# Splitting the keys' product into 16-bit parts and moving two inverse roots to GpSimd, in an eight-core transformer kernel

## The chip, the cores and the metric

The kernel runs on eight cores of one Trainium2 chip. Each core takes four of the 32 sequences, and the cores exchange nothing. The metric is the device time of the slowest core in microseconds (us). A core has TensorE (PE in the profile, its weight loads PEld), VectorE (DVE), ScalarE (ACT), GpSimd (POOL) and SyncE (SP), which here only issues loads and stores.

## The reference, cut to what matters

For x of 32 sequences of 128 tokens by 128 features, and a context of the same shape, four blocks add to x, each behind a normalisation of its own (called norm 1 to 4 here):

```python
x = x + read_top32(norm(x), ctx)          # one head, softmax over the 32 best scores
x = x + relu_ffn(norm(x))                 # 64 scalars, each through 16 hinges
x = x + tanh(gate) * cross_attention(norm(x) * gamma + beta, ctx)   # 16 heads of 64
x = x + moe(norm(x))                      # 8 experts of 512, gelu, best 2 by softmax
# in cross_attention: kv = ctx @ w_kv; k, v = split(kv)   (both 1024 wide)
# norm(x) = (x - mean) / sqrt(var + 1e-5); norm 3 and its own normalisation are one step, with
# the scale 1 + 1e-5 and the addend 1e-10 under the root
```

## The kernel before

The program is written engine by engine: each engine runs its own list of instructions in order, and semaphores hold the lists together. The four sequences (j) are worked on in two pairs (p). What the change touches, by the names and lines of the kernel:

- **Loads.** SyncE issues x, the weights of the first block, the context (`ctxT`), `wk` and a few others at once (lines 241 to 247). Behind the second mask of the first block (line 253) it issues expert 0, `wv`, experts 1 and 2, `wq`, experts 3 to 5, `wo` and the rest.
- **Fills.** The keys and values of the third block depend on the context alone, so TensorE makes them as filler between the steps of blocks 1 and 2 (`fill`, lines 391 to 408): fills 0 to 7 are the eight chunks of keys (line 405, fp32, 512 columns), 8 to 15 the values (line 408). ScalarE copies each out of one of two PSUM banks (`copy_fill`, line 750), and fill f waits for copy f - 2. Their places are written out by hand in both lists: fills 4 and 5 ahead of the second pair's transposed masks, 6 ahead of its `attend`, 7 to 9 ahead of norm 2's first turn, 10 between its turns (`turn_x`), 11 behind the hinge products, 12 to 14 ahead of norm 3's first turn, 15 behind it.
- **First block.** VectorE finds the 32 best scores (`choose`, lines 1000 to 1026: `max`, `match_replace`, and a masked exponential `maskedA`, which waits for ScalarE's `exps_a`). TensorE transposes the mask, ScalarE copies it, TensorE multiplies (`attend`), VectorE updates x (`update_a`, line 1037).
- **Norms.** VectorE makes mean and variance (`moments`, `aggregate`). In norms 1 to 3 ScalarE takes the square root (`deviation`, line 747), VectorE inverts it and applies it (`apply`, line 976). For that ScalarE loads the table of the root before norm 2 and that of the exponential again behind norm 3 (`table`, line 742). In norm 4 GpSimd raises the variance to the power -0.5 instead (`invert`, lines 286 to 292).
- **Second block.** Ten hinges run as ScalarE activations (line 843) and TensorE products with the diagonals `diag`, six on VectorE (lines 1058 to 1075).
- **Third block.** ScalarE's and VectorE's copies of the queries, then sixteen half units u: scores, maxima, exponentials (`exps`, line 873), GpSimd's normalisation (line 373), transposes, values, projection.
- **Expert weights.** TensorE multiplies the experts in three 16-bit products: a high part, and the rest as a low part. The parts of each 128x512 weight are made by GpSimd in six steps (`split_steps`, lines 306 to 323: two scalings, two casts to the high part, two subtractions for the low part). For experts 1 and 3 ScalarE makes the high parts (`upper_w1`, `upper_w2`). GpSimd splits experts 0 to 4 between its other work, and puts the steps of the last three (from `E_L` = 5) one by one behind the normalisations:

```python
            for u in range(2 * UNITS):
                ...
                pool.tensor_tensor(pv, pv, prec[:, u % 4, :].unsqueeze(2).to_broadcast([P, 4, P]),
                                   ALU.mult).then_inc(c_norm, 1)
                if u != 11:
                    next(last, None)
            for _ in last:
                pass
            invert(1)
```

- **Fourth block.** VectorE makes the gates (`gap`, `gates`, lines 1248 to 1276) and, for each of sixteen steps s (eight experts, two pairs), the low part of the hidden layer (`split_h`, line 1215), which the second-layer products (lines 643 to 645) wait for. Its list begins `gap(0)`, `split_h(0)`, `gates(0)`, `split_h(1)`. TensorE's list has the first layers two steps ahead, and the transposed gates (line 667) ahead of the second layer of step 1.

Of the kernel before, what the change touches and what calls it, by code (L numbers as in the profile page):

```python
# [26 lines left out]
P = 128  # L27
# [16 lines left out]
LN_EPS = 1e-5  # L44
W1SCALE = 256
# [33 lines left out]
def build(nc, t, out):  # L79
    with ExitStack() as ctx:  # L80
# [31 lines left out]
        eps = sb("eps", [P, 2])  # L112
# [45 lines left out]
        w2lo = sb("w2lo", [P, E, HID], F16)  # L158
        xhi = sb("xhi", [P, N], F16)
# [26 lines left out]
        def pair(a, p):  # L186
# [15 lines left out]
            "ld_x", "ld_ctx", "ld_wa", "ld_wa2", "ld_rows", "ld_cols", "ld_b2e", "ld_wk", "ld_wv", "ld_wq", "ld_wo"))  # L202
        ld_e = [sem(f"ld_e{e}") for e in range(E)]
# [28 lines left out]
        E_A, E_L = 1, 5  # L232
# [7 lines left out]
        def _(sp):  # L240
# [32 lines left out]
        def _(pool):  # L273
            own = Own(pool, pool_own)
            own.did(pool.memset(power[:, :], -0.5))
            pool.memset(eps[:, 0:1], LN_EPS)
            pool.memset(eps[:, 1:2], LN_EPS * LN_EPS).then_inc(eps_ok, 1)
            pool.wait_ge(ld_wa, 16)
            pool.wait_ge(ld_cols, 16)
            pool.wait_ge(b_bias, 1)  # L280
            pool.tensor_tensor(diag[:, :, :], ident.unsqueeze(1).to_broadcast([P, PE_H, P]),
                               cols[:, C_W2:C_W2 + PE_H].unsqueeze(2).to_broadcast([P, PE_H, P]),
                               ALU.mult).then_inc(b_diag, 1)


            def invert(p):

                s = slice(JP * p, JP * (p + 1))
                pool.wait_ge(var_d, p + 1)
                own.did(pool.tensor_scalar(var[:, s], mv[:, s, 1], 1.0, LN_EPS, ALU.mult, ALU.add))  # L290
                own.after()
                pool.tensor_tensor(rstd[:, s], var[:, s], power[:, :], ALU.pow).then_inc(rstd_d, 1)
# [7 lines left out]
            def lower(e, one, two):  # L300
                own.after(one)
                pool.tensor_tensor(w1lo[:, e, :], w1raw[:, e, :], w1hi[:, e, :], ALU.subtract)
                own.after(two)
                pool.tensor_tensor(w2lo[:, e, :], w2raw[:, e, :], w2hi[:, e, :], ALU.subtract).then_inc(e_split, 1)

            def split_steps(e):
                pool.wait_ge(ld_e[e], 32)
                one = scale_w1(e)
# [3 lines left out]
                own.after(one)  # L312
                three = own.did(pool.tensor_scalar(w1hi[:, e, :], w1raw[:, e, :], 1.0, 0.0, ALU.mult, ALU.add))
                yield
                own.after(two)
# [5 lines left out]
                own.after(four)  # L321
# [33 lines left out]
            one = scale_w1(3)  # L355
            two = scale_w2(3)
# [4 lines left out]
            lower(3, one, two)  # L361
            split_expert(4)
            last = split_last()
            for u in range(2 * UNITS):
# [4 lines left out]
                if u == 12:  # L369
                    invert(0)  # L370
# [8 lines left out]
            invert(1)  # L379
# [979 lines left out]
```

## Time and profile before

| | |
|---|---|
| median of 3 runs | 134.54 us (134.44 to 134.64) |
| the profiled execution | 134.51 us, span of its slowest core 132.7 us (core 4) |
| spans of the eight cores | 132.1 to 132.7 us, granted clock 0.999 to 1.000 |
| busy on core 4 | PE 124.2, ACT 103.5, DVE 91.2, POOL 59.7 us |
| table loads on ACT | 5 of 1.28 us |

The span is the time from the first to the last instruction of a core; the execution's own time has about 1.8 us around it. A row of a timeline has the start and the duration in us, the engine, the line, the operation, what it writes and reads, and in brackets the idle time ahead of it with the engine that ended it. The chain of work is followed back from the last instruction to whatever released each one. POOL's spans are rough.

### The profile page before, as it was taken

How to read it: one execution, taken by the hardware profiler on the slowest of the kernel's cores; microseconds unless marked ns; L12 is line 12 of the kernel's file. 1: busy time of each engine (PE TensorE's matmuls, PEld its weight loads, DVE VectorE, ACT ScalarE, POOL GpSimd, SP SyncE). 2: the span in 40 equal slices, each digit the busy share in tenths (PEclk: the TensorE clock that was granted, in tenths of full speed). 3: DMA queues.
4: the chain of work that ended last, by engine and by line, in shares of the span. 5: the costliest groups of instructions: out<-in, count | busy, mean ns of one | idle time of the engine just before them, and what ended most of it. 6: DMA issues, size and time to landing. Idle time of an engine off the chain costs nothing.

```text
span 132.7 us, 3230 instructions; the slowest of 8 cores (132.1 to 132.7 us)
## 1 busy us (share of the span) xinstructions
PE 124.2 (94%) x1150; PEld 94.7 (71%) x1150; DVE 91.2 (69%) x285; ACT 103.5 (78%) x294; POOL 59.7 (45%) x77
## 2 busy tenths in 40 slices
PE   6998989979999999889999969999999999999992
PEld 2364534346436677768888848999899999989992
DVE  0729995669563698757768886487657896656783
ACT  4158996889489583977888984899979999988950
POOL 1051509679918996999797979101100000000000
PEclk9999999999999999999999999999999999999999
DMA  4870299999300000000000000000000000100001
GB/s 111 159 279 2 39 280 341 298 306 344 143 0 0 0 0 0 7 0 2 5 2 0 5 0 0 0 5 0 0 5 0 5 2 0 40 7 0 5 0 40
DMA packets 4352, 8.07 MB, mean 61 GB/s; under 512 B 616, under 2 KB 1392, under 8 KB 4336
## 3 DMA queue, kind: packets, MB, share of 16 engines
q1 hardware_dynamic: 4336, 7.86, 19.8%
q8 instruction: 9, 0.15, 0.5%
q14 instruction: 7, 0.06, 0.1%
HBM read 7.60 MB, written 0.26 MB: 59 GB/s over the span
## 4 chain that ended last, share of the span: by engine, by line
PE 70%; POOL 12%; DVE 6%; ACT 6%; issue 4%; DVEq 0%; POOLq 0%; ACTq 0%
POOL pr L373 7%; PE ps L643 6%; PE ps L645 5%; PE ps L644 5%; PE ps L599 5%; PE ps L600 5%; PE ps L601 5%; PE ps L413 4%; PE ps L408 4%; PE ps L593 4%; PE ps L493 4%; PE ps L576 3%; PE ps L562 3%; PE ps L520 3%; PE ps L551 3%
## 5 line engine op out<-in xcount | busy, mean ns | idle before, releaser
L873 ACT ACTIVATE pr<-ps,nmax 128x128 f32<-128x128 f32 x64 | 22.6, 373 | 6.1 <-DVE nmax L1104 6.1
L922 ACT ACTIVATE kT<-ps,cols_sb 128x256 f32<-128x256 f32 x44 | 17.2, 474 | 2.3 <-PE ps L601 2.0
L373 POOL TENSOR_TENSOR pr<-pr,prec 128x512 f32<-128x512 f32 x16 | 16.6, 1038 | 3.8 <-DVE prec L1112 3.7
L601 PE MATMUL ps<-xhi,w1lo 128*128 128x256 f16 x64 | 17.4, 273 | 0.0
L600 PE MATMUL ps<-xlo,w1hi 128*128 128x256 f16 x64 | 17.4, 272 | 0.0
L599 PE MATMUL ps<-xhi,w1hi 128*128 128x256 f16 x64 | 17.4, 272 | 0.0
L1215 DVE TENSOR_TENSOR kT<-kT 128x1024 f16<-128x1024 f32 x10 | 12.2, 1225 | 6.3 <-ACT kT L936 6.3
L643 PE MATMUL ps<-w2hi,kT 128*128 128x128 f16 x88 | 15.3, 219 | 0.1
L645 PE MATMUL ps<-w2hi,kT 128*128 128x128 f16 x88 | 15.3, 219 | 0.0
L644 PE MATMUL ps<-w2lo,kT 128*128 128x128 f16 x88 | 15.3, 219 | 0.0
L1104 DVE TENSOR_REDUCE nmax<-ps 128x4 f32<-128x512 f32 x16 | 10.8, 677 | 5.7 <-PE ps L551 5.7
L1119 DVE COPY pts<-ps 128x512 f32<-128x512 f32 x16 | 11.0, 685 | 4.6 <-PE ps L562 4.6
L873 ACT ACTIVATION_READ_ACCUMULATOR pr<-ps,nmax 128x1 f32 x64 | 13.6, 213 | 0.0
L936 ACT ACTIVATE kT<-kT 128x1024 f16<-128x1024 f32 x11 | 11.6, 1057 | 0.7
L562 PE MATMUL ps<-wa_sb,pr 128*128 128x128 f32 x64 | 10.2, 282 | 1.9 <-POOL pr L373 1.9
L562 PEld LDWEIGHTS ps<-wa_sb,pr 128*128 128x128 f32 x64 | 7.0, 141 | 4.3 <-POOL pr L373 3.6
L551 PE MATMUL ps<-kT,qT 64*128 64x128 f32 x128 | 9.3, 285 | 0.0
L551 PEld LDWEIGHTS ps<-kT,qT 64*128 64x128 f32 x128 | 7.8, 187 | 1.8 <-issue 1.5
L643 PEld LDWEIGHTS ps<-w2hi,kT 128*128 128x128 f16 x88 | 8.7, 99 | 0.5 <-issue 0.3
L1231 DVE SCALAR_TENSOR_TENSOR vA<-ps,gw,vA 128x128 f32<-128x128 f32 x28 | 8.5, 344 | 0.7 <-PE ps L645 0.7
L1215 DVE TENSOR_TENSOR vC<-vC 128x1024 f16<-128x1024 f32 x5 | 6.1, 1224 | 4.2 <-ACT vC L936 4.2
L405 PE MATMUL ps<-ctxT_sb,wk_sb 128*128 128x512 f32 x16 | 8.2, 606 | 0.7 <-ACT kT L753 0.7
(148 smaller groups left out, 326.4 us busy)
## 6 DMA issues: line engine op xcount, KB each, us to landing
w1raw<-w SPq DMA_DIRECT2D x8, 256.0 KB, 7.6
w2raw<-w SPq DMA_DIRECT2D x8, 256.0 KB, 8.1
wk_sb<-wk SPq DMA_DIRECT2D x1, 512.0 KB, 6.7
wv_sb<-wv SPq DMA_DIRECT2D x1, 512.0 KB, 5.4
wq_sb<-wq SPq DMA_DIRECT2D x1, 512.0 KB, 7.8
wo_sb<-wo SPq DMA_DIRECT2D x1, 512.0 KB, 11.0
wa_sb<-wa SPq DMA_DIRECT2D x2, 192.0 KB, 4.9
rows_sb<-rows SPq DMA_DIRECT2D x1, 320.0 KB, 7.0
```

Of the source, the lines that this page charges most:

```text
L373: pool.tensor_tensor(pv, pv, prec[:, u % 4, :].unsqueeze(2).to_broadcast([P, 4, P]), ALU.mult).then_inc(c_norm, 1)
L551: ins = pe.matmul(blk(bank(2 * (n % 2) + e), a), qT[r, 4 * g + a, P * j:P * (j + 1)], kT[r, 4 * g + a, P * j:P * (j + 1)], start=True, sto ...
L562: ins = pe.transpose(blk(bank(PT[u % 2]), a), blk(pr[:, u % 4, :], a), ident)
L599: pe.matmul(dst, wh, ah, start=True, stop=False)
L600: pe.matmul(dst, wh, al, start=False, stop=False)
L601: return pe.matmul(dst, wl, ah, start=False, stop=True)
L643: pe.matmul(result(s, i), hh, w2hi[:, e, w], start=(c == 0), stop=False)
L644: pe.matmul(result(s, i), hh, w2lo[:, e, w], start=False, stop=False)
L645: ins = pe.matmul(result(s, i), hl, w2hi[:, e, w], start=False, stop=(c == HC - 1))
L873: ins = act.activation(blk(pr[:, u % 4, :], a), blk(bank(u % 4), a), ACT.Exp, scale=-1.0, bias=nmax[:, u % 4, a:a + 1], accum_out=psums[:, ...
L922: act.activation(hid[s % 3][:, c, :], bank(L1[c])[:, 0:HALF], ACT.Gelu, scale=1.0 / W1SCALE, bias=cols[:, C_MB1 + k:C_MB1 + k + 1]).then_i ...
L1215: dve.tensor_tensor(hlo[s % 3], hid[s % 3], hhi[s % 3], ALU.subtract).then_inc(d_hlo, 1)
```

## The change

The keys are made as three 16-bit products. GpSimd scales `wk` by 256 and splits it in two halves, the first thing it does; the parts lie where the last two experts' parts come later, so those two wait for the last fill. VectorE splits the context ahead of `choose`. The inverse roots of norms 2 and 3 become `invert` on GpSimd, and the two table loads between norms 1 and 4 in ScalarE's list go (the one for the gelu stays). GpSimd makes `diag` and the second block's bias later, splits experts 0 and 1 behind norm 2 and expert 2 behind norm 3, and takes experts 3 to 7 into the slots between normalisations; ScalarE makes the high parts of experts 1, 2 and 3. `wv` is loaded ahead of expert 0, fill 10 moves behind the hinge products and fill 11 behind the second block's output products.

```diff
+        EARLY = slice(E - 2, E)
+        wkhi, wklo = [w[:, EARLY, :].rearrange("p e n -> p (e n)") for w in (w1hi, w1lo)]
+        spare = oT[:, 0].rearrange("p c n -> p (c n)").bitcast(F16)
+        ctxhi, ctxlo = spare[:, 0:N], spare[:, N:2 * N]
...
-        E_A, E_L = 1, 5
+        E_A, E_L = 2, 3
...
             sp.wait_ge(a_p, JP)
+            sp.dma_start(wv[:, :], t["wv"]).then_inc(ld_wv, 16)
             load_expert(0)
-            sp.dma_start(wv[:, :], t["wv"]).then_inc(ld_wv, 16)
...
-            pool.wait_ge(b_bias, 1)
-            pool.tensor_tensor(diag[:, :, :], ident.unsqueeze(1).to_broadcast([P, PE_H, P]),
-                               cols[:, C_W2:C_W2 + PE_H].unsqueeze(2).to_broadcast([P, PE_H, P]),
-                               ALU.mult).then_inc(b_diag, 1)
...
-            def invert(p):
...
+            def split_kv(w, hi, lo, mark, halves=(0, 1)):
+                for half in halves:
+                    part = slice(N * half, N * (half + 1))
+                    own.did(pool.tensor_scalar(w[:, part], w[:, part], float(WKVSCALE), 0.0, ALU.mult, ALU.add))
+                    own.after()
+                    own.did(pool.tensor_scalar(hi[:, part], w[:, part], 1.0, 0.0, ALU.mult, ALU.add))
+                    own.after()
+                    pool.tensor_tensor(lo[:, part], w[:, part], hi[:, part], ALU.subtract).then_inc(mark, 1)
+            pool.wait_ge(ld_wk, 16)
+            split_kv(wk, wkhi, wklo, wk_split)
+            def invert(n, p, scale=1.0, add=LN_EPS):
...
-                pool.wait_ge(var_d, p + 1)
-                own.did(pool.tensor_scalar(var[:, s], mv[:, s, 1], 1.0, LN_EPS, ALU.mult, ALU.add))
+                pool.wait_ge(var_d, 2 * (n - 1) + p + 1)
+                own.did(pool.tensor_scalar(var[:, s], mv[:, s, 1], scale, add, ALU.mult, ALU.add))
                 own.after()
                 pool.tensor_tensor(rstd[:, s], var[:, s], power[:, :], ALU.pow).then_inc(rstd_d, 1)
...
-            def lower(e, one, two):
...
+            MADE = (1, 2, 3)
...
+                if e in MADE:
+                    pool.wait_ge(e_hi, 2 * MADE.index(e) + 2)
...
-                own.after(one)
-                three = own.did(pool.tensor_scalar(w1hi[:, e, :], w1raw[:, e, :], 1.0, 0.0, ALU.mult, ALU.add))
-                yield
-                own.after(two)
-                four = own.did(pool.tensor_scalar(w2hi[:, e, :], w2raw[:, e, :], 1.0, 0.0, ALU.mult, ALU.add))
-                yield
-                own.after(three)
...
+                if e in MADE:
+                    own.after(one)
+                else:
+                    own.after(one)
+                    three = own.did(pool.tensor_scalar(w1hi[:, e, :], w1raw[:, e, :], 1.0, 0.0, ALU.mult, ALU.add))
+                    yield
+                    own.after(two)
+                    four = own.did(pool.tensor_scalar(w2hi[:, e, :], w2raw[:, e, :], 1.0, 0.0, ALU.mult, ALU.add))
+                    yield
+                    own.after(three)
...
                 for e in range(E_L, E):
+                    if e == E - 2:
+                        pool.wait_ge(f_copy, NF)
                     yield from split_steps(e)
...
             add_bias(boA[:, :], J, bias_a)
+            pool.wait_ge(ld_wa, 16)
+            pool.wait_ge(ld_cols, 16)
+            pool.tensor_tensor(diag[:, :, :], ident.unsqueeze(1).to_broadcast([P, PE_H, P]),
+                               cols[:, C_W2:C_W2 + PE_H].unsqueeze(2).to_broadcast([P, PE_H, P]),
+                               ALU.mult).then_inc(b_diag, 1)
+            invert(1, 0)
+            invert(1, 1)
+            add_bias(blk(rows, R_BOUT), 2 * J, bias_b)
             for e in range(E_A):
                 split_expert(e)
-            add_bias(blk(rows, R_BOUT), 2 * J, bias_b)
-            pool.wait_ge(ld_e[1], 32)
-            pool.wait_ge(e_hi, 2)
-            one = scale_w1(1)
-            lower(1, one, scale_w2(1))
-            split_expert(2)
-            pool.wait_ge(ld_e[3], 32)
-            pool.wait_ge(e_hi, 4)
-            one = scale_w1(3)
-            two = scale_w2(3)
+            invert(2, 0, 1.0 + LN_EPS, LN_EPS * LN_EPS)
+            invert(2, 1, 1.0 + LN_EPS, LN_EPS * LN_EPS)
             pool.wait_ge(tg_ok, 1)
             gated = own.did(pool.tensor_scalar(boC[:, :], blk(rows, R_BC), tgate[:, 0:1], 0.0, ALU.mult, ALU.add))
             pool.wait_ge(xn_ok, 3 * J)
-            lower(3, one, two)
-            split_expert(4)
+            for e in range(E_A, E_L):
+                split_expert(e)
             last = split_last()
             for u in range(2 * UNITS):
...
                 if u == 12:
-                    invert(0)
+                    invert(NORM_D, 0)
...
-            invert(1)
+            invert(NORM_D, 1)
...
                 if f == 0:
-                    pe.wait_ge(ld_wk, 16)
+                    pe.wait_ge(ctx_split, 1)
+                if f % (CH // 2) == 0 and f < CH:
+                    pe.wait_ge(wk_split, f // (CH // 2) + 1)
...
                 if f < CH:
-                    pe.matmul(b, blk(wk, f), ctxT[:, :], start=True, stop=True).then_inc(f_mm, 1)
+                    hi, lo = blk(wkhi, f), blk(wklo, f)
+                    pe.matmul(b, hi, ctxhi, start=True, stop=False)
+                    pe.matmul(b, hi, ctxlo, start=False, stop=False)
+                    pe.matmul(b, lo, ctxhi, start=False, stop=True).then_inc(f_mm, 1)
                 else:
-                    j, half = divmod(f - CH, 2)
+                    half, j = divmod(f - CH, J)
...
             turn_x(1, 0, bank(TURN[0]))
-            fill(10)
             turn_x(1, 1, bank(TURN[1]))
...
-            fill(11)
+            fill(10)
...
                 ins.then_inc(b_o, 1)
-            fill(12)
-            fill(13)
-            fill(14)
+            for f in range(11, 15):
+                fill(f)
             turn_x(2, 0, bank(TURN[0]))
             fill(15)
...
-                dst = kT[:, f, :] if f < CH else vC[:, f - CH, :]
-                act.activation(dst, bank(FILL[f % 2]), ACT.Copy).then_inc(f_copy, 1)
+                if f < CH:
+                    dst = kT[:, f, :]
+                else:
+                    half, j = divmod(f - CH, J)
+                    dst = vC[:, 2 * j + half, :]
+                act.activation(dst, bank(FILL[f % 2]), ACT.Copy, scale=1.0 / WKVSCALE if f < CH else 1.0).then_inc(f_copy, 1)
...
-            table(ACT.Sqrt)
             copy_fill(4)
             copy_pa(1)
-            copy_fill(5)
-            deviation(1, 0, 0)
-            copy_fill(6)
-            copy_fill(7)
-            deviation(1, 1, 0)
-            copy_fill(8)
-            copy_fill(9)
+            for f in range(5, 10):
+                copy_fill(f)
             copy_x(1, 0)
             upper_w1(1)
-            copy_fill(10)
             copy_x(1, 1)
             upper_w2(1)
...
-            upper_w1(3)
-            upper_w2(3)
+            copy_fill(10)
+            upper_w1(2)
             copy_fill(11)
+            upper_w2(2)
             copy_fill(12)
-            deviation(2, 0, 1, 1.0 + LN_EPS)
             copy_fill(13)
             copy_fill(14)
             copy_x_c(0)
-            deviation(2, 1, 1, 1.0 + LN_EPS)
             copy_fill(15)
-            table(ACT.Exp)
...
                 copy_q(c)
                 if c == 3:
                     copy_x_c(1)
+            upper_w1(3)
+            upper_w2(3)
             exps(0)
             exps(1)
...
+                if n == 0:
+                    dve.wait_ge(std_ok, p + 1)
                     own.did(dve.reciprocal(rstd[:, s], std[:, s]))
-                    dve.wait_ge(var_ok, 2 * n + p + 1)
-                if n >= 1:
+                    dve.wait_ge(var_ok, p + 1)
+                    own.after()
+                else:
+                    dve.wait_ge(rstd_d, 2 * (n - 1) + p + 1)
+                    dve.wait_ge(var_d, 2 * (n - 1) + p + 1)
+                    own.after()
...
+            dve.wait_ge(ld_ctx, 16)
+            own.did(dve.tensor_scalar(ctxhi, ctxT[:, :], 1.0, None, ALU.mult))
+            own.after()
+            dve.tensor_tensor(ctxlo, ctxT[:, :], ctxhi, ALU.subtract).then_inc(ctx_split, 1)
```

## Rows read from the trace of the kernel before

**Rows 1.** Page, part 4: the chain's shares by engine.
```profile
PE 70%; POOL 12%; DVE 6%; ACT 6%; issue 4%; DVEq 0%; POOLq 0%; ACTq 0%
```

**Rows 2.** The chain in order of time: start, us that count, engine, line.
```profile
11.59 0.86 PE ps L405 x2
...
18.02 1.28 ACT L742
...
20.34 1.39 issue
...
81.91 0.11 PE ps L601
```

**Rows 3.** Timeline of all engines, 0 to 24 us.
```profile
2.57 0.43 SPq L245 DMA_DIRECT2D wk_sb<-wk  x1
...
10.27 0.49 DVE L1010 MAX8 top<-sA 128x8 f32<-128x128 f32 x2 [2.33 <-ACT sA L784]
...
14.20 0.29 DVE L1025 SCALAR_TENSOR_TENSOR maskedA<-work,ps 128x128 f32<-128x128 f32 x1 [0.21 <-ACT ps L806]
...
18.67 0.08 DVE L1025 DVE_READ_ACCUMULATOR maskedA<-work,ps 128x1 f32 x1
```

**Rows 4.** Page, part 6: KB of one load, us from issue to landing.
```profile
wk_sb<-wk SPq DMA_DIRECT2D x1, 512.0 KB, 6.7
```

**Rows 5.** Timeline of GpSimd.
```profile
23.30 1.15 POOL L322 TENSOR_TENSOR w2lo<-w2raw,w2hi 128x512 f16<-128x512 f32 x1
...
28.79 1.15 POOL L302 TENSOR_TENSOR w1lo<-w1raw,w1hi 128x512 f16<-128x512 f32 x1
...
71.91 0.19 POOL L290 TENSOR_SCALAR var<-mv 128x2 f32<-128x2 f32 x1 [0.35 <-DVE mv L955]
72.19 0.71 POOL L292 TENSOR_TENSOR rstd<-var,power 128x2 f32<-128x2 f32 x1
...
75.98 0.62 POOL L295 TENSOR_SCALAR w1raw<-w1raw 128x512 f32<-128x512 f32 x1
...
79.03 1.04 POOL L373 TENSOR_TENSOR pr<-pr,prec 128x512 f32<-128x512 f32 x1
...
82.31 1.16 POOL L322 TENSOR_TENSOR w2lo<-w2raw,w2hi 128x512 f16<-128x512 f32 x1
```

**Rows 6.** Timeline of VectorE, four single instructions.
```profile
23.32 1.22 DVE L976 TENSOR_SCALAR xn<-x_res,mv,rstd 128x128 f32<-128x128 f32 x1
...
29.50 0.47 DVE L1075 SCALAR_TENSOR_TENSOR ownB<-ps,cols_sb,ownB 128x256 f32<-128x256 f32 x1
...
75.16 0.93 DVE L976 TENSOR_SCALAR xn<-x_res,mv,rstd 128x128 f32<-128x128 f32 x1
...
76.02 0.66 DVE L976 TENSOR_SCALAR xn<-x_res,mv,rstd 128x128 f32<-128x128 f32 x1
```

**Rows 7.** Timeline of all engines, 24 to 48 us.
```profile
28.12 4.66 ACT L843 ACTIVATE hidB<-ps,c,cols_sb 128x256 f32<-128x256 f32 x10 [0.65 <-PE ps L486]
...
36.12 0.25 DVE L955 BATCH_NORM_AGGREGATE mv<-stats 128x2 f32<-128x6 f32 x2
...
37.25 0.60 DVE L976 TENSOR_SCALAR xn<-x_res,mv,rstd 128x128 f32<-128x128 f32 x2
...
44.72 0.37 ACT L873 ACTIVATE pr<-ps,nmax 128x128 f32<-128x128 f32 x1 [1.43 <-DVE nmax L1104]
```

**Rows 8.** Timeline of VectorE, the first experts.
```profile
85.09 0.16 DVE L1257 TENSOR_TENSOR gd<-g 128x2 f32<-128x2 f32 x1
...
88.38 1.22 DVE L1215 TENSOR_TENSOR kT<-kT 128x1024 f16<-128x1024 f32 x1 [0.56 <-ACT kT L936]
```

**Rows 9.** Timeline of TensorE there: second layer 0, gates, second layer 1.
```profile
88.83 0.22 PE L643 MATMUL ps<-w2hi,kT 128*128 128x128 f16 x1
...
91.48 0.38 PE L667 MATMUL ps<-wa_sb,gw 128*8 128x128 f32 x2
91.70 0.22 PE L643 MATMUL ps<-w2hi,kT 128*128 128x128 f16 x1
```

More of the change, by code:

```diff
@@ L44 @@
 LN_EPS = 1e-5
+WKVSCALE = 256
 W1SCALE = 256
@@ L311, in split_steps @@
                 yield
-                own.after(one)
-                three = own.did(pool.tensor_scalar(w1hi[:, e, :], w1raw[:, e, :], 1.0, 0.0, ALU.mult, ALU.add))
-                yield
-                own.after(two)
-                four = own.did(pool.tensor_scalar(w2hi[:, e, :], w2raw[:, e, :], 1.0, 0.0, ALU.mult, ALU.add))
-                yield
-                own.after(three)
+                if e in MADE:
[8 more added lines that the diff above has]
+                    own.after(three)
                 pool.tensor_tensor(w1lo[:, e, :], w1raw[:, e, :], w1hi[:, e, :], ALU.subtract)
                 yield
-                own.after(four)
+                if e in MADE:
+                    own.after(two)
+                else:
+                    own.after(four)
                 pool.tensor_tensor(w2lo[:, e, :], w2raw[:, e, :], w2hi[:, e, :], ALU.subtract).then_inc(e_split, 1)
@@ L742, in table, with deviation @@
                 act.activation(scrap[:, 0:1], eps[:, 0:1], func)
-            def deviation(n, p, eps_col, scale=1.0):
+            def deviation(p):
                 js = slice(JP * p, JP * (p + 1))
-                act.wait_ge(var_ok, 2 * n + p + 1)
-                act.activation(std[:, js], mv[:, js, 1], ACT.Sqrt, bias=eps[:, eps_col:eps_col + 1],
-                               scale=scale).then_inc(std_ok, 1)
+                act.wait_ge(var_ok, p + 1)
+                act.activation(std[:, js], mv[:, js, 1], ACT.Sqrt, bias=eps[:, 0:1]).then_inc(std_ok, 1)
             def copy_fill(f):
                 act.wait_ge(f_mm, f + 1)
-                dst = kT[:, f, :] if f < CH else vC[:, f - CH, :]
-                act.activation(dst, bank(FILL[f % 2]), ACT.Copy).then_inc(f_copy, 1)
+                if f < CH:
[4 more added lines that the diff above has]
+                act.activation(dst, bank(FILL[f % 2]), ACT.Copy, scale=1.0 / WKVSCALE if f < CH else 1.0).then_inc(f_copy, 1)
             def copy_x(n, p):
@@ L768, in _ @@
             table(ACT.Sqrt)
[L769 to L770 removed]
+            deviation(0)
+            deviation(1)
             copy_x(0, 0)
@@ L959, in aggregate, with apply @@
                         ins.then_inc(mark, 1)
-            def apply(p, n, invert=True):
+            def apply(p, n):
                 js = PAIRS[p]
                 s = slice(js[0], js[-1] + 1)
-                if invert:
-                    dve.wait_ge(std_ok, 2 * n + p + 1)
+                if n == 0:
+                    dve.wait_ge(std_ok, p + 1)
                     own.did(dve.reciprocal(rstd[:, s], std[:, s]))
-                    dve.wait_ge(var_ok, 2 * n + p + 1)
-                if n >= 1:
+                    dve.wait_ge(var_ok, p + 1)
+                    own.after()
+                else:
+                    dve.wait_ge(rstd_d, 2 * (n - 1) + p + 1)
+                    dve.wait_ge(var_d, 2 * (n - 1) + p + 1)
+                    own.after()
                     dve.wait_ge(turned, J * (n - 1) + JP * (p + 1))
-                own.after()
-                if not invert:
-                    dve.wait_ge(var_d, p + 1)
                 for j in js:
@@ L1141, in norm_d @@
                 yield
-                dve.wait_ge(rstd_d, p + 1)
-                apply(p, NORM_D, invert=False)
+                apply(p, NORM_D)
             def go_on(steps, n=1):
```

16 lines of the change are left out of this document (5 added, 11 removed).

## Prediction

> **What bounds the kernel now.** I read the chain of work that ended last before anything else. By its shares [rows 1] TensorE carries 70% of it, GpSimd 12%, ScalarE and VectorE 6% each. Most of the time is TensorE's own work, so an edit elsewhere is worth only what it moves at the places where the chain leaves TensorE. The chain in order of time [rows 2] shows such a place ahead of norm 2: ScalarE's table load at 18.02, and then 1.39 us in which VectorE waits for the attention product that stands behind that load. From about 81.9 to the end the chain is TensorE almost without a break, in 16-bit products of 256 columns that count 0.11 us each. Third I read the timeline of all engines from the loads to the first mask [rows 3], with the landing of `wk` [rows 4]; fourth GpSimd's own timeline [rows 5], because the change gives GpSimd the most new work; fifth the durations of single VectorE instructions beside it [rows 6]; then norms 2 and 3 [rows 7] and the first experts, VectorE and TensorE [rows 8, 9]. All times are core 4's, the profiled one (span 132.7, run 134.51, median of the runs 134.54; so the sum needs no shift).
>
> **Keys.** `wk` lands 6.7 us after its issue at 2.57, so at 9.27 [rows 3, 4]. GpSimd then makes six instructions: scalings and casts of 0.62, subtractions of 1.15, with 0.09 between dependent ones (`var` ends at 72.10, `rstd` starts at 72.19) [rows 5]. First half: 9.3 + 0.62 + 0.09 + 0.62 + 0.09 + 1.15 = 11.9; second half 14.4. Fill 0 stood in the chain for 0.86, from 11.59 to 12.45 [rows 2]; three 16-bit products of 512 columns are 3 x 2 x 0.11 = 0.66. With a start at 12.0 and its own latency, fill 0 now ends near 12.8, 0.37 later, and the set-up products, `wvo` and `exps_a(0)` are queued behind it. VectorE already waited 0.21 for `exps_a(0)` [rows 3], so the whole choice of the top 32 comes 0.37 later. The eight fills save 1.6 us of TensorE, which I cost at nothing here, since TensorE waits for ScalarE's copies between them. The context's split on VectorE I also cost at nothing: at most two instructions half as wide as the 1.22 us one of [rows 8], 1.2 us, in an idle stretch of 2.33 us ahead of the first `max` [rows 3]; without that cover it would delay the choice by those 1.2.
>
> **Norm 2.** The square-root load (1.28, and a short activation behind it) stands ahead of copies 4 to 6, and so of fill 6 and the second attention product, which VectorE awaits 1.39 us [rows 2]. With it gone, the next bound is the last mask, at 18.75 [rows 3] + 0.37 = 19.12; its transpose, copy and product take about 1.7, so x is updated from 20.85 instead of 21.73. Then the inverse root: GpSimd needs 0.19 + 0.09 + 0.71 [rows 5] where ScalarE and VectorE needed about 0.8. But before, the first apply took 1.22 instead of about 0.3 (0.60 for two [rows 7]) because it ended only behind GpSimd's subtraction [rows 5, 6]; in the changed order no weight split stands there. Against that, the second pair's var and power fall on the first pair's applies and can hold them, or be held, by up to 0.7. `wv` goes ahead of expert 0 and fill 10 no longer stands between the two turns. Going through ScalarE's queue (five fill copies of 0.6, a turn copy, a weight copy, the second turn copy), the second turn copy ends near 25.1 and the ten hinge activations start at 26.25 instead of 28.12 [rows 7]: -1.9, bounds -1.3 and -2.1.
>
> **Norm 3.** The hinge stretch keeps its length. GpSimd adds the bias until 25.3, splits expert 0 (4.6) and expert 1 (3.4) and is free at 33.3, before the variance at 34.5: 1.2 us of cover, and each us beyond would be a us lost. From the variance to the apply it was 37.25 - 36.37 = 0.88 [rows 7]; through GpSimd it is 1.07, so +0.2 for each pair. Behind the second power GpSimd scales the output bias (0.36, no wait ahead of it), which can hold the second pair's first apply: 0 to 0.36. Four fills now stand behind the hinge products instead of three (0.86 on TensorE), so the first turn waits for fill 14, not for its apply: of the 1.9, 1.0 is left at the first query. Then the second table load of this stretch, as long as the one in [rows 2], is gone, the query copies need not wait for it, and the first scores gain again. The weight copies of expert 3 (1.2 us) now precede the first exponentials, covered by ScalarE's idle 1.43 [rows 7], just. Sum at the first exponential: 43.15 against 44.72, -1.55.
>
> **Attention.** GpSimd's fifteen slots between normalisations now hold five subtractions instead of four, at other places: one is 0.5 later, but the one that held up u = 13 becomes a short step. I take -0.1, between -0.2 and +0.1. At the first expert the changed kernel is thus 1.65 ahead, bounds 1.1 and 2.0.
>
> **What is left for GpSimd.** Experts 3 to 7 are 4 + 4 x 6 = 28 steps, where 5 to 7 were 18. Fifteen go into the slots, so 13 are left instead of 3: 1.1 + 2 x 4.6 = 10.3 us. In the times of before, GpSimd ends its last normalisation at 80.07 [rows 5], the slot's subtraction near 81.2, and the rest near 91.45; before, it was done at 83.47 [rows 5]. But VectorE works on the gates and the first splits of hidden layers from 85.09 [rows 8]. Three applies show what that costs. An apply of 0.3 took 1.22 and ended 0.09 behind GpSimd's instruction (24.45, 24.54); another took 0.93 from 75.16, and the next, right behind it, 0.66, ending 0.08 behind GpSimd's next one (75.98 + 0.62 = 76.60, 76.68) [rows 5, 6]. So such instructions alternate: each waits for the GpSimd instruction under way. Not all do: a VectorE instruction with one operand in PSUM took its 0.47 in the middle of GpSimd's subtraction at 28.79 [rows 5, 6]. Among the gates' instructions, the ones with two inputs in SBUF (`gd`, `gm`, `gw`, the splits) have no row beside a busy GpSimd. Bounds: no delay, like the one with PSUM, and the full one, like the applies. I take the full one, as they, like the applies, touch SBUF alone. Stepping them against GpSimd's 1.15, 1.15, 0.6 x 4, 1.15, 1.15: `gd` runs at 85.8, the first split of a hidden layer ends at 89.4 to 90.1, `gw` at 91.8 to 93.4, the second split at 94.05 to 94.65 (the early ends if casts and two-column scalings escape). TensorE took them at 88.83, 91.48 and 91.70 [rows 9], so it loses 2.4 to 2.95; I take 2.5. Afterwards VectorE catches up and nothing of it comes back.
>
> The Trainium skill (SBUF — State Buffer, section "Who interferes with whom") says that a VectorE instruction with two SBUF inputs contends with a GpSimd instruction that reads SBUF, and that whoever starts first keeps the shared ports for its whole instruction. By it the sum is +0.85; by the unheld row alone, -1.65. No run here shows the two-input case yet; the applies agree with it.
>
> **Sum.** 134.51 - 1.65 + 2.5 = 135.36.
>
> **Rivals.** (1) Faster: two-input instructions are not held. Then only the cast and the two scalings wait; the first split ends at 87.5, `gw` at 89.3, the second split at 90.55, all ahead of TensorE, and 134.51 - 1.65 = 132.9. For it: the unheld row; against it: three held ones. It decides where the second split ends before 91.70. (2) Small instructions slip between GpSimd's and only the long splits wait, one instruction of 1.15 each: first split 88.3, second 91.9, a loss of 0.2 or, with some of the small ones held too, up to 2; about 134.0. For it: VectorE's small ones last 0.16 [rows 8]; against: the pair at 75.16 and 76.02, back to back, let GpSimd in between. (3) The front gains little, because GpSimd, with 5.1 us of key split ahead of all else, is late for norm 3 or TensorE's four fills are the bound: a gain of 0.5 and the full loss, 136.5. Against it: 1.2 us of cover.
>
> **Numbers.** Forecast 0.52 (its own range 134.8 to 136.0), rival 1 0.28, rival 2 0.14, rival 3 0.06. Faster or slower by over 0.2% (0.27 us, about what a measurement of this kernel can tell): rival 1 and half of rival 2 are faster, 0.36; 0.05 of rival 2 and 0.04 of the forecast's low end make no difference, 0.09; the rest is slower, 0.55. The range runs from rival 1's 132.7 to 135.9, which leaves out the upper end of the forecast, rival 3, and the front's best case.
>
> **What would show it.** Right: hinge activations start 1.5 to 2 us earlier, no table loads between norms 1 and 4, GpSimd busy without a break to about 90, the first two 1,024-wide splits on VectorE recorded at more than 1.22, and TensorE idle for over 2 us between the second and fourth first-layer products. Wrong: those splits at 1.22 (rival 1); or hinge activations less than 1 us earlier, GpSimd still splitting when norm 3's variance is ready (rival 3).

## The result, and the profile after

The changed kernel takes 135.91 us (median of 5 runs, 135.44 to 136.36), the kernel before 134.61 us (134.44 to 134.75) beside it: ratio 1.0079, 95% interval 1.0049 to 1.0109. By the ratio it is slower by 1.06 us (0.66 to 1.47); the two medians differ by 1.30. The forecast was slower by 0.85, to 135.36, so the median lies 0.55 above it.

The time can be split at five instructions that every core executes: VectorE's first update of x behind attention A, ScalarE's first hinge activation, VectorE's first maximum of the scores, `gd` of the first gates, and the last combine. The start of each was read from the timelines of all eight cores; the table has the means over the cores of the profiled executions.

| stretch | before | after | difference | forecast |
|---|---|---|---|---|
| start to first update of x | 18.68 | 18.93 | +0.25 | +0.37 |
| update of x to hinge | 9.12 | 7.02 | -2.10 | -2.27 |
| hinge to first maximum | 15.88 | 16.78 | +0.90 | +0.35 |
| first maximum to `gd` | 41.08 | 40.87 | -0.21 | -0.1 |
| `gd` to last combine | 45.32 | 47.38 | +2.06 | +2.5 |
| sum | 130.08 | 130.98 | +0.90 | +0.85 |

The last three stretches are the same on all eight cores within 0.05 us, so a difference of 0.1 in them can be read. The cores differ only ahead of the hinge, and in the profiled executions they differ more than before: hinge activations start between 25.23 and 27.21 us, where before it was 27.51 to 28.12. An execution ends with its latest core. In the profiled one of the changed kernel that is core 3, whose last combine comes 1.24 us behind the mean of the cores, as its key weights landed late and its TensorE clock fell (last section); in the profiled one before, the latest core was 0.33 behind the mean. Over all executions on record the two kernels do not differ in this: the latest core's span is on average 0.72 us above the mean of the cores for the changed kernel, and 0.6 to 0.8 for the kernel before, by chip. The mean spans are 133.28 against 132.3 us (132.7 on one chip of four), which fits the 0.90 of the table and the 1.06 of the ratio. (Executions in the slow state, a second state with a lower clock, are left out of these averages.)

(The page of the changed kernel is of core 3, the latest; the rows below are of core 4, as before, unless the text says otherwise.)

The chain of work that ended last, by engine, from the page after; it answers to [rows 1]:

```profile
PE 58%; POOL 13%; DVE 11%; issue 7%; DMA 4%; ACT 3%; SPq 1%; POOLq 0%; DVEq 0%
```

TensorE falls from 70% to 58% of the chain and VectorE rises from 6% to 11%. VectorE's share comes from the first gates: in order of time it carries 8.9 us of this chain between 84.4 and 93.4 us, where the chain before has no VectorE at all between 82 and 95. The timeline of the first gates shows why. Start, duration, engine; core 4 of the changed kernel; the rows answer to [rows 5, 8, 9]:

```profile
82.74 1.17 POOL L331 TENSOR_TENSOR w1lo<-w1raw,w1hi 128x512 f16<-128x512 f32 x1
...
82.95 0.24 DVE L1276 MAX8 g<-lg 128x8 f32<-128x8 f32 x2
...
83.22 0.71 DVE L1278 TENSOR_TENSOR gd<-g 128x2 f32<-128x2 f32 x1
...
83.85 1.18 POOL L337 TENSOR_TENSOR w2lo<-w2raw,w2hi 128x512 f16<-128x512 f32 x1
...
84.05 0.16 DVE L1280 FIND_INDEX8 gi<-g,lg 128x8 uint32<-128x8 f32 x1
...
84.25 0.80 DVE L1282 CAST gif<-gi 128x4 f32<-128x4 uint32 x1
...
85.08 1.13 DVE L1285 TENSOR_TENSOR gm<-cols_sb,gif 128x16 f32<-128x16 f32 x2
...
86.14 1.71 DVE L1236 TENSOR_TENSOR kT<-kT 128x1024 f16<-128x1024 f32 x1
...
86.72 1.60 POOL L328 TENSOR_SCALAR w2hi<-w2raw 128x512 f16<-128x512 f32 x1
...
88.44 1.12 DVE L1295 TENSOR_TENSOR gm<-gm,g 128x16 f32<-128x16 f32 x2
...
89.60 1.02 DVE L1297 TENSOR_TENSOR gw<-gm 128x16 f32<-128x16 f32 x1
...
90.54 1.21 DVE L1236 TENSOR_TENSOR kT<-kT 128x1024 f16<-128x1024 f32 x1
...
91.90 0.22 PE L663 MATMUL ps<-w2hi,kT 128*128 128x128 f16 x1 [0.84 <-DVE kT L1236]
```

GpSimd splits weights without a break until 90.59, fourteen steps behind its last normalisation. `gd` took 0.16 before and takes 0.71: it ends at 83.93, 0.02 behind the end of GpSimd's subtraction (82.74 + 1.17 = 83.91). The cast, `gm` and `gw` do the same, and the first split takes 1.71 instead of 1.22. The hold goes the other way too: GpSimd's cast of 0.63 takes 1.60 at 86.72, when VectorE's split was there first. The second split starts 7.32 us behind `gd`, as GpSimd ends, and takes 1.21; before it started 3.29 behind `gd` [rows 8]. Of these 4.0 us TensorE loses 2.06, as it had work in hand for the rest.

The third stretch, norm 3; the same timeline, answering to [rows 7]:

```profile
25.56 4.67 ACT L859 ACTIVATE hidB<-ps,c,cols_sb 128x256 f32<-128x256 f32 x10 [0.65 <-PE ps L507]
...
32.42 3.94 PE L430 MATMUL ps<-wv_sb,ctxT_sb 128*128 128x512 f32 x8
...
34.91 0.60 DVE L993 TENSOR_SCALAR xn<-x_res,mv,rstd 128x128 f32<-128x128 f32 x2 [0.80 <-POOL rstd L302]
...
36.20 0.38 PE L406 MATMUL ps<-wa_sb,xn 128*128 128x128 f32 x2
...
37.51 1.32 PE L540 MATMUL ps<-x,wq_sb 128*128 128x256 f32 x4
...
38.67 0.38 PE L406 MATMUL ps<-wa_sb,xn 128*128 128x128 f32 x2
...
41.15 1.16 PE L571 MATMUL ps<-kT,qT 64*128 64x128 f32 x16
...
43.07 0.37 ACT L887 ACTIVATE pr<-ps,nmax 128x128 f32<-128x128 f32 x1 [0.39 <-DVE nmax L1126]
```

The normalised rows are ready at 35.51, but the first turn (L406) starts at 36.20, behind the four value fills of L430. The queries (L540) follow, then the second turn and the first scores (L571). The exponentials wait 0.39 for their maximum, so the weight copies of expert 3 ahead of them cost nothing.

### The profile page after: what moved, and what is told of

Read it like the earlier page. It is cut to its first block, busy times and chain, and to the rows that moved or that the text cites. A ratio compares the mean times of both kernels' runs of the same rounds, so it can differ in the third digit from the quotient of the medians.

```text
span 134.5 us, 3255 instructions; the slowest of 8 cores (132.7 to 134.5 us)
## 1 busy us (share of the span) xinstructions
PE 123.8 (92%) x1158; PEld 95.2 (71%) x1158; DVE 95.3 (71%) x283; ACT 101.2 (75%) x288; POOL 68.8 (51%) x88
## 4 chain that ended last, share of the span: by engine, by line
PE 58%; POOL 13%; DVE 11%; issue 7%; DMA 4%; ACT 3%; SPq 1%; POOLq 0%; DVEq 0%
PE ps L663 5%; POOL pr L390 5%; PE ps L665 5%; PE ps L664 5%; PE ps L596 5%; PE ps L619 4%; PE ps L621 4%; PE ps L620 4%; PE ps L582 4%; DMA cols_sb<-cols 4%; PE ps L514 4%; PE ps L613 3%; PE ps L571 2%; DVE kT L1236 2%; DVE xn L993 2%
## 5 line engine op out<-in xcount | busy, mean ns | idle before, releaser
L1236 DVE TENSOR_TENSOR kT<-kT 128x1024 f16<-128x1024 f32 x10 | 12.7, 1270 | 4.4 <-ACT kT L952 4.4
L571 PE MATMUL ps<-kT,qT 64*128 64x128 f32 x128 | 9.3, 285 | 0.0
L337 POOL TENSOR_TENSOR w2lo<-w2raw,w2hi 128x512 f16<-128x512 f32 x8 | 9.3, 1159 | 0.0
L331 POOL TENSOR_TENSOR w1lo<-w1raw,w1hi 128x512 f16<-128x512 f32 x8 | 9.2, 1156 | 0.0
L571 PEld LDWEIGHTS ps<-kT,qT 64*128 64x128 f32 x128 | 7.8, 187 | 1.8 <-issue 1.5
```

Of the source, the lines that this page charges most:

```text
L571: ins = pe.matmul(blk(bank(2 * (n % 2) + e), a), qT[r, 4 * g + a, P * j:P * (j + 1)], kT[r, 4 * g + a, P * j:P * (j + 1)], start=True, sto ...
L1236: dve.tensor_tensor(hlo[s % 3], hid[s % 3], hhi[s % 3], ALU.subtract).then_inc(d_hlo, 1)
```

## Experiments

Each ratio is to the kernel before on the same chip, with its 95% interval; stretches are those of the table, from the profiled execution of each run. The runs were made on four chips, on which the kernel before took 134.77 to 135.28 us, so across runs the ratios are to be compared, not the times.

**GpSimd reading beside the gates, in the kernel before.** Nothing of the change is in it.

```
  for _ in last:
      pass
+ dump = kA[:, :].bitcast(F16)[:, 0:HID]
+ for _ in range(7):
+     own.after()
+     own.did(pool.tensor_tensor(dump, w1raw[:, 0, :], w1hi[:, 0, :], ALU.subtract))
  invert(1)
```

> The kernel before, with seven more subtractions of 128x512 on GpSimd (two inputs in SBUF, result into a tile that is no longer used) behind its last weight split, about 8 us in the stretch of the gates; nothing else is changed and nobody waits for them but the last inverse root. Theory A: VectorE's gates and first two splits are held as in the changed kernel, 1.8 to 2.5 us lost, 136.4 to 137.1. Theory B: 134.6, as before.

Measured: 137.64 us, ratio 1.0197 (1.0140 to 1.0254). All stretches are those of the kernel before, but `gd` to last combine is 47.90 instead of 45.32, on every core. The loss of 2.58 is just above the 1.8 to 2.5 expected, the time above 137.1. Its timeline:

```profile
83.13 9.53 POOL L382 TENSOR_TENSOR kA<-w1raw,w1hi 128x512 f16<-128x512 f32 x7
...
84.79 0.75 DVE L1261 TENSOR_TENSOR gd<-g 128x2 f32<-128x2 f32 x1
...
91.59 1.11 DVE L1280 TENSOR_TENSOR gw<-gm 128x16 f32<-128x16 f32 x1
...
92.62 1.21 DVE L1219 TENSOR_TENSOR kT<-kT 128x1024 f16<-128x1024 f32 x1
```

**GpSimd writing only.** The same place, with `pool.memset(kA[:, :], 0.0)` fourteen times in place of the seven subtractions.

> The kernel before, with fourteen memsets of 128x512 (32-bit) on GpSimd in the same place, so GpSimd writes SBUF for some us in the stretch of the gates and reads nothing. If it is GpSimd's reading that holds VectorE: 134.6 as before, gd and the first splits at 0.16 and 1.22. If any GpSimd instruction on SBUF holds VectorE: up to 2 us lost, 135.5 to 136.6.

Measured: 134.63 us, ratio 0.9988 (0.9961 to 1.0015); `gd` to last combine 45.32.

```profile
83.04 8.10 POOL L381 MEMSET kA<- 128x512 f32 x14
...
84.72 0.16 DVE L1260 TENSOR_TENSOR gd<-g 128x2 f32<-128x2 f32 x1
...
85.20 0.17 DVE L1264 CAST gif<-gi 128x4 f32<-128x4 uint32 x1
...
85.58 1.22 DVE L1218 TENSOR_TENSOR kT<-kT 128x1024 f16<-128x1024 f32 x1
```

So 9.5 us of reads cost 2.58 us and 8.1 us of writes nothing (of the gates' instructions only the two scalings took longer, 0.38 instead of 0.23 together). What holds VectorE here is GpSimd's reading of SBUF. It needs no part of the change to do so.

**The leftover behind the gates.** In the changed kernel the last inverse root, which waits for a variance that VectorE makes behind the gates, goes ahead of the leftover:

```
+ invert(NORM_D, 1)
  for _ in last:
      pass
- invert(NORM_D, 1)
```

> The changed kernel, with one edit: the last inverse root of GpSimd stands ahead of the weight splits that are left over after the last normalisation, no longer behind them. It waits for the variance that VectorE makes only behind the first gates and the first two splits of hidden layers, so GpSimd is silent while VectorE works on these. Theory A (the leftover splits hold VectorE's instructions at the gates): from gd to the last combine 45.3 to 45.8 us where the changed kernel has 47.4, the first two 1,024-wide splits at 1.22, time 133.8 to 134.5. Theory B (the loss is made in the front, by the key split and the spread of the cores, and the holds fall on slack of VectorE): no change, 135.7 to 136.0. Theory C (the leftover only moves and holds the splits of later hidden layers as much): 135 to 136, with TensorE waiting at the third to sixth expert.

Measured: 138.47 us, ratio 1.0283 (1.0235 to 1.0330): slower than all three theories had it. The gates are free: `gd` takes 0.16, and the second split starts 3.30 behind `gd`, as before. But `gd` to last combine is 49.93. Waits of core 4 from 83 to 107 us (who waits for whom: us in total, times, longest), and GpSimd's timeline there:

```profile
POOL var L300 <- DVE mv L971: 11.2, 1, 11.2
...
PE ps L619 <- POOL w2lo L337: 4.4, 2, 2.9
```

```profile
91.84 0.19 POOL L300 TENSOR_SCALAR var<-mv 128x2 f32<-128x2 f32 x1 [11.21 <-DVE mv L971]
...
104.90 1.15 POOL L337 TENSOR_TENSOR w2lo<-w2raw,w2hi 128x512 f16<-128x512 f32 x1
```

GpSimd idles 11.2 us and then makes experts 6 and 7 too late. TensorE waits for them 4.4 us. The loss has turned from a hold into a deadline: the leftover must not run beside the gates, yet expert 7 must be ready near 101.7 us (an estimate: TensorE takes it at 106.10, less the 4.4 of its two waits).

**The leftover divided.** So much as fits ahead of the gates, a pause for them, and then the rest:

```
+ for _ in range(5):
+     next(last)
+ pool.wait_ge(d_hlo, 2)
+ for _ in range(2):
+     next(last)
+ invert(NORM_D, 1)
  for _ in last:
      pass
- invert(NORM_D, 1)
```

> The changed kernel with GpSimd's leftover splits divided in two: as much as fits before the gates (the last subtraction of expert 5, four scalings and casts of expert 6), then a wait for the second split of a hidden layer, then the two subtractions of expert 6, the last inverse root, and expert 7. No engine has other work than in the changed kernel. Theory A (the only loss behind attention is that GpSimd's reads hold VectorE at the gates; in the run with the whole leftover behind the variance, TensorE lost it again at experts 6 and 7, which came too late): expert 6 is ready near 92, expert 7 near 99, before TensorE asks for them near 99 and 102; from gd to the last combine 45.3 to 45.8 us, time 133.6 to 134.2. Rival (the held time comes back in the later experts, whose VectorE work is held instead): 135 or more, with splits of over 1.5 us at the third to sixth expert and TensorE waiting for them.

Measured: 133.89 us, ratio 0.9936 (0.9911 to 0.9962). `gd` to last combine is 45.32, to the hundredth that of the kernel before. Its timeline:

```profile
83.15 0.16 DVE L1283 TENSOR_TENSOR gd<-g 128x2 f32<-128x2 f32 x1
...
85.71 0.17 DVE L1302 TENSOR_TENSOR gw<-gm 128x16 f32<-128x16 f32 x1
...
87.75 1.16 POOL L331 TENSOR_TENSOR w1lo<-w1raw,w1hi 128x512 f16<-128x512 f32 x1 [5.06 <-DVE kT L1241]
...
88.98 2.12 DVE L1241 TENSOR_TENSOR vC<-vC 128x1024 f16<-128x1024 f32 x1 [0.80 <-ACT vC L957]
...
97.24 1.15 POOL L337 TENSOR_TENSOR w2lo<-w2raw,w2hi 128x512 f16<-128x512 f32 x1
```

The third split is held too and takes 2.12 instead of 1.23, and nobody pays: a single held instruction there falls on VectorE's slack of 0.80. At the gates of the changed kernel, seven dependent steps are held in a row.

**Fill 10 moved.** What makes norm 3's stretch longer? On TensorE fill 10 goes into its wait for the first hinge activation, and one fill fewer stands ahead of the turn:

```
+ fill(10)
  pe.wait_ge(b_diag, 1)
  ...
- fill(10)
+ fill(11)
  ...
- for f in range(11, 15):
+ for f in range(12, 15):
```

> The changed kernel with the move of fill 10 alone, the leftover splits as in the changed kernel. If the fills bind norm 3: hinge to first maximum 15.9 to 16.1, gd to the last combine 47.4 as in the changed kernel, time 135.0 to 135.2. If the inverse roots bind: 135.9.

> The kernel of the run with the divided leftover, and value fill 10 moved on TensorE into the 0.75 us in which it waits for the first hinge activation; fill 11 takes its place behind the hinge products, so three fills and not four stand behind the branch's output product. If the fills are what makes norm 3's stretch 0.9 us longer than before: from the hinge to the first maximum 15.9 to 16.1 us in place of 16.8, time 0.7 to 0.9 below that run, near 133.1. If it is GpSimd's inverse roots (two instructions and the output bias between variance and apply): no gain, or 0.1.

Called "both moves" below: this one and the divided leftover. Measured: the move alone 135.05 us, ratio 1.0033 (1.0012 to 1.0055); both moves 132.88 us, ratio 0.9876 (0.9852 to 0.9900). Hinge to first maximum is 16.19 in both, a little above the 16.1 expected: of the 0.90, the fourth fill ahead of the turn is 0.59 and 0.31 stays. Core 4 of the run with both moves:

```profile
26.33 4.66 ACT L865 ACTIVATE hidB<-ps,c,cols_sb 128x256 f32<-128x256 f32 x10 [0.65 <-PE ps L512]
...
33.19 2.94 PE L435 MATMUL ps<-wv_sb,ctxT_sb 128*128 128x512 f32 x6
...
35.67 0.60 DVE L999 TENSOR_SCALAR xn<-x_res,mv,rstd 128x128 f32<-128x128 f32 x2 [0.79 <-POOL rstd L302]
...
36.07 0.58 PE L411 MATMUL ps<-wa_sb,xn 128*128 128x128 f32 x2
...
41.33 1.16 PE L577 MATMUL ps<-kT,qT 64*128 64x128 f32 x16
```

Now the turn follows its apply, and the apply waits for GpSimd's root. The first apply starts 9.34 behind the hinge, where before it was 9.13 [rows 7], and the first scores 15.00, where before it was 14.68. I read the 0.3 us as the price of norm 3's two roots on GpSimd; no run puts these roots back, so that is not shown.

**Keys in 32 bits again**, alone and with both moves (GpSimd's and VectorE's splits, the three products and the scale are taken out; norms and order stay):

> The changed kernel with one part undone: the keys are again one 32-bit product for each fill, so neither GpSimd's split of the key weights nor VectorE's split of the context is there; norms 2 and 3 and the order of work are those of the changed kernel. Theory A (my sum): fill 0 and the choice 0 to 0.4 us earlier, the loss at the gates unchanged, 135.2 to 135.9, and cores that lie closer together. Theory B (the key split makes the kernel slower): 134.0 or less. The other way: if the 16-bit keys gain in the fills, 136.2 or more.

> Both moves, and the keys in 32 bits again, so of the change only norms 2 and 3 and the order of work are left. By my sum and by the run with the 32-bit keys alone, the 16-bit keys are worth 0.0 to 0.2 us: 133.0 to 133.3 if the run with both moves gives 133.1. If the 16-bit keys do pay once GpSimd is out of the way of the gates: over 0.4 us slower than that run.

Measured: alone 135.75 us, ratio 1.0075 (1.0050 to 1.0100), so no difference from the change with its 1.0079; with both moves 133.10, ratio 0.9889 (0.9864 to 0.9914), not to be told from 0.9876 either. Alone, start to first update of x is 18.65 (18.93 with 16-bit keys), update of x to hinge 7.39 on every core (7.02 in the mean, 6.78 at least). The key split makes the choice 0.28 us later and the stretch behind it, with the fills, 0.37 shorter. One pair of executions is little for the first of these: over all that were profiled, the first update comes at 18.93 to 19.20 in the eight kernels with 16-bit keys (mean 19.05) and at 18.50 to 18.80 in the six without (mean 18.67), so 0.38 later.

**Table loads put back** into the kernel with both moves (`table(ACT.Sqrt)` ahead of copy 4, `table(ACT.Exp)` behind copy 15):

> The kernel with the divided leftover and the moved fill 10, and ScalarE's two table loads put back where the kernel before had them (a square root's ahead of copy 4, the exponential's behind copy 15), each with its one-column activation, 1.5 us together; the inverse roots stay on GpSimd. So the run prices the loads alone. My sum, first load: the hinge 0.9 to 1.9 us later. Second load: by my sum the first maximum gains 0.5 without it, so hinge to first maximum 16.7 to 16.8 with it; by the traces of before and after (TensorE is 2.48 us from the second turn to the first scores in both) it is covered, 16.19 unchanged. Time 133.8 to 134.3 if only the first costs, up to 135 if both do. Rival (ScalarE has room for the first too): 132.9.

Measured: 133.51 us, ratio 0.9901 (0.9872 to 0.9930). The interval overlaps that of the run without the loads, 0.9876; the stretches are clearer. Hinge to first maximum stays 16.19. Core 4:

```profile
18.47 1.28 ACT L768 ACT_TABLE_LOAD   x1
...
21.87 0.61 DVE L1067 SCALAR_TENSOR_TENSOR x_res<-ps,rA,x_res 128x128 f32<-128x128 f32 x2 [0.83 <-DVE rA L1061]
...
38.94 1.28 ACT L768 ACT_TABLE_LOAD   x1
...
40.59 0.81 ACT L887 ACTIVATE qT<-ps 128x256 f32<-128x256 f32 x2 [0.15 <-PE ps L546]
```

The first load brings VectorE's wait back and moves the hinge by 0.67 in the mean (25.95 to 26.62), less than the 0.9 to 1.9 expected; 0.58 of it lie behind the first update of x (6.96 to 7.54). The second is free: ScalarE is done with it at 40.44 and still waits 0.15 for TensorE's query.

**Value weights behind expert 0** in the load queue, in the kernel with both moves:

> The same kernel, with the value weights loaded behind expert 0, as in the kernel before, and no longer ahead of it. Value fill 8 then has to wait for the landing, near 21.5 to 22.5 by the trace of before, where it now starts at 20.7 to 21.2. If the place of the load is part of the front's gain: first mask to hinge 12.0 to 13.0 in place of 11.44 to 11.9, time 133.4 to 134.2. If it is not: 132.9.

Measured: 135.19 us, ratio 1.0015 (0.9990 to 1.0041): by the ratios 1.9 us lost, above what I expected. The hinge comes 1.21 later in the mean; TensorE waits for the load on every core, 0.4 to 1.9 us, and longest on core 0, whose hinge comes last. Core 0, TensorE:

```profile
24.16 1.98 PE L435 MATMUL ps<-wv_sb,ctxT_sb 128*128 128x512 f32 x4 [1.91 <-DMA wv_sb<-wv]
```

**Fill 10 moved in the kernel before** (from between norm 2's turns into the same wait, its copy behind the hinge activations):

> The kernel before with the move of fill 10 alone: on TensorE from between the two turns of norm 2 into the wait for the first hinge activation, and its copy on ScalarE behind the ten hinge activations. Nothing of the change is in it. If the order of the fills, and not the inverse roots, makes a part of the front's gain: the hinge 0.3 to 0.8 us earlier, hinge to first maximum 15.9 to 16.2, time 133.9 to 134.4. If the place between the turns was covered by ScalarE's queue: 134.6 to 134.9.

Measured: 134.13 us, ratio 0.9956 (0.9921 to 0.9992); the hinge 0.56 earlier in the mean, the stretch behind it 15.89, as before. A part of the front's gain is thus the place of one fill and has nothing to do with norms or keys.

**The turn copy ahead of the weight copy.** Why do the cores of the changed kernel spread between 6.78 and 7.73 ahead of the hinge? ScalarE, core 0 of the changed kernel:

```profile
23.26 0.38 ACT L780 ACTIVATE x<-ps 128x256 f32<-128x256 f32 x1
24.46 0.63 ACT L784 ACTIVATE w1hi<-w1raw 128x512 f16<-128x512 f32 x1 [0.83 <-DMA w2raw<-w]
25.00 0.37 ACT L780 ACTIVATE x<-ps 128x256 f32<-128x256 f32 x1
```

The second turn copy stands behind a weight copy that waits for expert 1. The kernel with both moves, and these two exchanged:

```
- upper_w1(1)
  copy_x(1, 1)
+ upper_w1(1)
```

> The kernel with the divided leftover and the moved fill 10, and one exchange on ScalarE: the second turn copy of norm 2 goes ahead of the weight copy of expert 1, which waits for that expert's landing (0.83 us on core 0 of the changed kernel) with the turn copy queued behind it. If this landing is what spreads the cores between norm 2 and the hinge: first update of x to hinge 6.2 to 6.8 on all cores in place of 6.78 to 7.26, time 132.3 to 132.7. If TensorE's value fills or VectorE's second apply bind there: 6.78 as the least, 132.7 to 132.9.

Measured: 133.14 us, ratio 0.9859 (0.9825 to 0.9894). Update of x to hinge is 6.62 to 6.78 on all cores, against 6.78 to 7.26: the spread of this stretch falls from 0.48 to 0.16. The time is above the 132.3 to 132.7 expected, on a chip where the kernel before took 135.28; the ratio is not to be told from the 0.9876 of the run without the exchange. These two are the best versions: 1.2 to 1.4% below the kernel before.

## Why the prediction was right or wrong, step by step

**Contention at the gates: right in mechanism, 0.44 too large.** Forecast +2.5 (2.4 to 2.95), measured +2.06. GpSimd was busy to `gd` + 7.4 us, and `gd`, the cast, `gm`, the scalings and `gw` ended with GpSimd's instructions, as the step said. The step let every instruction wait for one of GpSimd's, which is too much. The second of two without a wait between them can pass behind the first: the scalings took 0.58 and 0.16, the second pair of `gm` 1.04 and 0.16, while the first pair was held twice, 0.55 and 0.66. `MAX8` and `FIND_INDEX8`, which touch SBUF alone too, were not held at all (0.24 for two and 0.16 each, as before, in the middle of GpSimd's subtractions). Two of the signs named did not come as said: only the first 1,024-wide split took more than 1.22, as GpSimd was done when the second started, and TensorE's two idles there are 0.82 and 0.84, not over 2 us. How the 0.44 divides among these was not measured. The Trainium skill (SBUF — State Buffer, section "Who interferes with whom") says that a VectorE instruction with two SBUF inputs contends with a GpSimd instruction that reads SBUF and not with one that only writes it; by it memsets are harmless. The trace agrees: `gd` 0.75 beside subtractions, 0.16 beside memsets. Rivals 1 and 2 fall with the held `gd`, `gm` and `gw`, and the divided leftover, which gives back the whole 2.06, leaves no other loss behind attention.

**Norm 2: right at the hinge, in part by luck.** Forecast -1.9 at the hinge, measured -1.85 in the mean. But the forecast held -2.27 for the stretch from the update of x to the hinge, and with the keys undone, so by the norms and the order of work alone, this stretch falls from 9.12 to 7.39, by 1.73. The other 0.37 comes from the cheaper key fills, which the prediction costed at nothing. The parts that runs priced one by one are the square-root load, 0.67 in the kernel with both moves (I had 0.88 from the wait of 1.39 [rows 2]), the place of the value weights, 1.21 in the same kernel, and the place of fill 10, 0.56 in the kernel before. They overlap and don't add up to the whole: when one is gone another binds.

**Norm 3: the mis-sized term.** I had the stretch 0.35 longer; it is 0.90. The first half of the step held: four fills bind the first turn, and 1.02 is lost up to the first query (10.93 behind the hinge before, 11.95 after; forecast 0.9). What failed is the next sentence, that with the second table load gone "the first scores gain again". By the sum that gain had to be 0.55; the first scores regain 0.11 (14.68 behind the hinge before, 15.59 after). From the second turn to the first scores it is 2.48 us before and after, TensorE's queries and their copies, and the load put back into the kernel with both moves cost nothing. First query, second turn and first scores of the kernel before, core 4:

```profile
39.05 1.43 PE L520 MATMUL ps<-x,wq_sb 128*128 128x256 f32 x4
...
40.32 0.38 PE L389 MATMUL ps<-wa_sb,xn 128*128 128x128 f32 x2
...
42.80 1.16 PE L551 MATMUL ps<-kT,qT 64*128 64x128 f32 x16
```

I had seen the load in the chain's neighbourhood and counted it without asking what ScalarE would wait for next.

**Keys: the cost right, a saving left out.** Over all profiled executions the choice is 0.38 later (forecast 0.37). But the eight cheaper fills, which I costed at nothing, give 0.37 back, so the 16-bit keys gain or lose nothing that the times can tell. The context's split lies in idle time, as said.

**Attention**: -0.21 against -0.1, at the edge of its bounds; no run took this term apart.

**What the sum owes to luck.** The terms give +0.90 for the mean core, where the forecast was +0.85, because two errors of opposite sign (0.55 at norm 3 and -0.44 at the gates) nearly cancel, and at the hinge the saving of the fills made up for a smaller gain of norm 2. That is luck. The sum also followed one core, and cores differ in what they lose at the start. Core 3 of the kernel before, whose first mask was the earliest, 13.44, had the longest stretch from update to hinge, 9.77, and TensorE waited there 0.80 for the value weights. In the run with 32-bit keys a core keeps what it lost: the stretch is 7.39 on all eight cores, and the spread of 1.3 us at the first mask arrives whole at the last combine.

**Rival 3** named four fills as a bound in norm 3, which they are for 0.59 us, but its gain of only 0.5 at the front did not come.

## What to carry to other kernels

Moving work to GpSimd costs time where VectorE has a chain of small dependent instructions on SBUF: here most of them waited for the GpSimd instruction under way, so 0.16 became 0.7 to 1.1. The work need not be less; it must lie elsewhere: a pause over 5 us at the right place recovered 2.06 us, a pause that was too long cost 2.6. A removed instruction is worth only the time that its engine would not have waited anyway, which a run that puts it back tells directly: of two table loads of 1.28 us one was worth about 0.6 and the other nothing.

## What the runs showed of the hardware

In the changed kernel's profiled execution, core 3 lost half its TensorE clock for a while. Its key weights landed late (GpSimd starts on them at 9.63, on core 4 at 8.47), TensorE stood idle for 1.05 us ahead of fill 0, and the products behind the wait came at half the pace. Timeline and windows of core 3 (for the window: stretch and length, busy time of PE, its loads, VectorE, ScalarE, GpSimd, then the granted clock and what the DMA moved):

```profile
12.29 0.38 PE L425 MATMUL ps<-oT,w1hi 128*128 128x512 f16 x1 [1.05 <-issue]
...
14.12 0.63 PE L425 MATMUL ps<-oT,w1hi 128*128 128x512 f16 x1
...
16.58 0.38 PE L425 MATMUL ps<-oT,w1hi 128*128 128x512 f16 x1
```

```profile
12.20:16.60 4.40, 4.31 (x19) 3.17 (x20) 2.40 (x19) 2.20 (x7) 3.97 (x5) 0.61 0.00 0
```

From 14.12 to 14.98 products of 512 columns start 0.43 us apart, the 1.2 GHz level, and 0.22 apart from 16.58, the 2.4 GHz level. Core 4, whose fill 0 did not wait, kept 1.00 throughout. The first update of x is at 20.30 on core 3 and at 18.50 on core 4; of these 1.80 us the key weights were 1.16 late, so about 0.64 falls to the stretch of the lower clock (an estimate, by subtraction). In the other four executions of the changed kernel no core's mean clock is below 0.999. In the run with the paused leftover, core 1 had a granted clock of 0.72 between 100 and 106 us, behind TensorE's wait of 2.86 us for expert 6, and core 4, with the same wait, had 1.00. `gd` to last combine was 49.93 on both: core 4 then waited another 1.52 us for expert 7, a wait that core 1 filled with its slower products. What decides whether a wait brings the lower level was not settled.
